# Six decoder layers with windowed attention: the stack's scores, softmax, attention product and engine orders written anew

## The edit

Only the stack is changed. The scores of all 16 heads are made in one go, and the 64 products are ordered so that neighbours use eight different places of the array (two groups of rows by four groups of columns), writing two PSUM banks. Mask, maximum, difference, sum and reciprocal of the softmax each become one instruction over both banks; so does the square sum of q, and that of k. The attention product is made transposed: the values are the weights and the transposed probabilities move through, so that its result is already what the output projection loads as weights; the transposes of the attention result and two of its four copies are gone. The inverse root takes one ordinary step and one step of higher order in place of three ordinary ones. The copy of x before it is split is gone. Every operation counts on a semaphore of its own, and the programs of all engines are in another order.

```diff
--- before.py
+++ after.py
...
-    xs = sb("xs", [P, 2, D])
-    att = sb("att", [P, INNER])
+    both_scores = banks[:, 4 * 512:6 * 512]
...
+    def rounds(body):
+        for it in range(-1, NIT + 3):
+            for j in range(GPB):
+                body(it, j, GPB * it + j)
...
+            def scores(t):
+                if not on(t):
+                    return
+                bank_turn(4, "dif", t + 1)
+                bank_turn(5, "dif", t + 1)
+                pe.wait_ge(s["qT_r"], 2 * t + 2)
+                pe.wait_ge(s["kT_r"], 2 * t + 2)
+                pe.nop(nofuse=True)
+                j = t % GPB
+                for c in range(4):
+                    for half_w in range(2):
+                        for par in range(2):
+                            for wpar in range(2):
+                                for hp in range(2):
+                                    pair, w = 2 * c + par, 2 * half_w + wpar
+                                    r = slice(64 * hp, 64 * hp + 64)
+                                    o = 64 * par + WIN * wpar
+                                    last = pe.matmul(
+                                        bank[4 + hp][o:o + WIN, P * c + 64 * half_w:P * c + 64 * half_w + 64],
+                                        qT[r, pair, WIN * w:WIN * w + WIN],
+                                        kT[r, pair, P * j + WIN * w:P * j + WIN * w + 64],
+                                        start=True, stop=True)
+                last.then_inc(s["sc"], 1)
...
+            def attend(t):
+                if not on(t):
+                    return
+                to = (6, 5)
+                bank_turn(to[0], "av_r", 2 * t + 1)
+                bank_turn(to[1], "av_r", 2 * t + 2)
+                need(pe, s["nr"], roots_to(t + 2))
+                pe.wait_ge(s["pT_r"], 2 * t + 2)
+                pe.wait_ge(s["v_r"], 2 * t + 2)
+                need_shifted(pe, t)
+                pe.nop(nofuse=True)
+                j = t % GPB
+                for pair in range(PAIRS):
+                    for wpar in range(2):
+                        for half_w in range(2):
+                            for hp in range(2):
+                                r = slice(64 * half_w, 64 * half_w + 64)
+                                v = (v_own if wpar else v_back)[r, j, DH * (2 * pair + hp):DH * (2 * pair + hp + 1)]
+                                q0 = 64 * (pair % 2) + WIN * wpar
+                                last = pe.matmul(
+                                    bank[to[half_w]][64 * hp:64 * hp + 64, 64 * pair + WIN * wpar:64 * pair + WIN * wpar + WIN],
+                                    v, pT[r, 4 * hp + pair // 2, q0:q0 + WIN], start=True, stop=True)
+                last.then_inc(s["av"], 1)
...
+            def body(it, j, t):
+                transpose_x(t + 2)
+                transpose_prob(t - 3, 1)
+                project(t, 2)
+                project(t, 3)
+                if j == 0:
+                    ffn_value(it - 3, 2)
+                if j == 3:
+                    ffn_gate(it - 2, 2)
+                if j == 1:
+                    ffn_out(it - 3)
+                transpose_q(t - 1, 0)
+                transpose_q(t - 1, 1)
+                if j == 2:
+                    ffn_gate(it - 2, 0)
+                if j == 1:
+                    ffn_transpose(it - 2)
+                attend(t - 3)
+                project(t, 4)
+                project(t, 5)
+                if j == 3:
+                    ffn_value(it - 2, 1)
+                if j == 2:
+                    ffn_gate(it - 2, 1)
+                transpose_k(t - 1, 0)
+                if j == 1:
+                    ffn_value(it - 2, 0)
+                project(t + 1, 0)
+                transpose_k(t - 1, 1)
+                project(t + 1, 1)
+                out_proj(t - 3)
+                transpose_prob(t - 2, 0)
+                scores(t - 1)
...
+            def copy_x(t):
+                if not on(t):
+                    return
+                need(act, s["xt_p"], t - 1)
+                if t % GPB == 0:
+                    need(act, s["fadd"], t // GPB - BATCH + 1)
+                act.copy(xs_part[:, t % 2, 0, :], stream[:, slot(t), :]).then_inc(s["xs_r"], 1)
...
+            def store_att(t, half_w):
+                if not on(t):
+                    return
+                act.wait_ge(s["av"], t + 1)
+                need(act, s["wo_p"], t)
+                act.copy(attT[:, :, 64 * half_w:64 * half_w + 64],
+                         bank[(6, 5)[half_w]][:, :].rearrange("p (c t) -> p c t", t=64)).then_inc(s["av_r"], 1)
...
+            def body(it, j, t):
+                if j == 1:
+                    store_value(it - 3, 2)
+                store_q(t - 2, 0)
+                store_q(t - 2, 1)
+                if j == 2:
+                    ffn_normT(it - 2)
+                exponentials(t - 3, 0)
+                exponentials(t - 3, 1)
+                if j == 3:
+                    store_gate(it - 2, 0)
+                store_att(t - 4, 0)
+                store_values(t - 1, 0)
+                store_values(t - 1, 1)
+                store_att(t - 4, 1)
+                if j == 0:
+                    store_value(it - 3, 1)
+                if j == 2:
+                    store_value(it - 2, 0)
+                if j == 3:
+                    store_gate(it - 2, 1)
+                squares(t, 0)
+                store_k(t - 2, 0)
+                squares(t, 1)
+                store_k(t - 2, 1)
+                copy_x(t + 2)
+                store_prob(t - 3, 0)
+                shift_x(t + 2)
+                store_prob(t - 3, 1)
+                squares(t, 2)
+                squares(t, 3)
+                if j == 3:
+                    store_gate(it - 2, 2)
...
+            def body(it, j, t):
+                if j == 0:
+                    ffn_product(it - 3, 2)
+                rotate(t, 0)
+                normalise_prob(t - 2, 0)
+                normalise_prob(t - 2, 1)
+                low_x(t + 3)
+                normalise(t, 0)
+                if j == 0:
+                    normalise_ffn(it - 2)
+                rotate(t, 1)
+                if j == 2:
+                    ffn_product(it - 2, 0)
+                normalise(t, 1)
+                if j == 3:
+                    ffn_product(it - 2, 1)
+                if j == 0:
+                    low_ffn(it - 2)
...
+            def square_sum(t, kind):
+                if not on(t):
+                    return
+                dve.wait_ge(s["sqr"], 4 * t + 2 * kind + 2)
+                dve.tensor_reduce(ssq[:, t % 2, HEADS * kind:HEADS * (kind + 1)],
+                                  sq[:, :, :].rearrange("p n (h d) -> p (n h) d", d=DH), AX.X, ALU.add).then_inc(s["red"], 1)
...
+            def root_step(t, n):
+                if not roots_on(t):
+                    return
+                row = norm_row(t)
+                lo = 0 if on(t) else NROOT
+                hi = NROOT + (GPB if row is not None else 0)
+                w, u, c, y = root_w[:, lo:hi], root_t[:, lo:hi], root_c[:, lo:hi], nrm[:, t % 2, lo:hi]
+                done = CHAIN * (roots_to(t) - 1)
+                if n == 0:
+                    need(dve, s["av_r"], 2 * min(t - 3, TILES - 1) + 1)
+                    if row is not None:
+                        dve.wait_ge(s["mv"], GPB * (row + 1))
+                        ins = dve.tensor_scalar(root_w[:, NROOT:], mv[:, :, 1], LN_EPS, None, ALU.add)
+                    if on(t):
+                        dve.wait_ge(s["red"], 2 * t + 2)
+                        ins = dve.tensor_scalar(root_w[:, 0:NROOT], ssq[:, t % 2, :], 1e-24, None, ALU.max)
+                else:
+                    dve.wait_ge(s["root"], done + n)
+                if n == 1:
+                    if on(t):
+                        need(dve, s["kn"], t - 1)
+                        need(dve, s["qn"], t - 1)
+                    if row is not None:
+                        need(dve, s["f3"], row)
+                    ins = rsqrt_guess(dve, y, w)
+                elif 2 <= n <= 4:
+                    ins = rsqrt_step_psum(dve, n - 2, y, w, u)
+                elif n == 5:
+                    ins = dve.tensor_tensor(u, w, y, ALU.mult)
+                elif n == 6:
+                    ins = dve.tensor_tensor(u, u, y, ALU.mult)
+                elif n == 7:
+                    ins = dve.tensor_scalar(c, u, 0.375, -1.25, ALU.mult, ALU.add)
+                elif n == 8:
+                    ins = dve.tensor_tensor(u, u, c, ALU.mult)
+                elif n == 9:
+                    ins = dve.scalar_tensor_tensor(out=y, in0=u, scalar=1.875, in1=y, op0=ALU.add, op1=ALU.mult)
+                ins.then_inc(s["nr" if n == CHAIN else "root"], 1)
...
+            def score_mask(t):
+                if not on(t):
+                    return
+                dve.wait_ge(s["sc"], t + 1)
+                x = both_scores.rearrange("p (c s) -> p c s", s=P)
```

(196 more changed lines are left out.)

765 lines of the change are left out of this document (202 added, 563 removed).

## The program it belongs to

```python
def local_attention(q, k, v):            # windows of 32 queries; each sees its own and the previous 32 keys
    ...
    sim = jnp.einsum('bhwie,bhwje->bhwij', bq, bk2) * QK_SCALE
    sim = jnp.where(mask, -jnp.finfo(sim.dtype).max, sim)
    attn = jax.nn.softmax(sim, -1)
    out = jnp.einsum('bhwij,bhwje->bhwie', attn, bv2)
...
def attn_layer(x, Wqkv, qs, ksc, Wo):
    q, k, v = jnp.split(x @ Wqkv, 3, -1)   # 16 heads of 64
    q = l2norm(q) * qs                     # and k likewise
    q = q * cos * scale + rotate_half(q) * sin * scale
    ...
    return local_attention(q, k, v) @ Wo
...
for i in range(DEPTH):                     # DEPTH = 6
    x = attn_layer(shift_tokens(x), ...) + x
    x = ffn_layer(shift_tokens(x), ...) + x
```

## Baseline

| what | value |
|---|---|
| time, median of 3 | 1967.76 us (1967.69 to 1970.95) |
| the profiled execution | 1971.39 us, its span 1969.6 us |
| TensorE matmul busy | 1818.7 us, 92% |
| VectorE busy | 1573.3 us, 80% |
| GpSimd busy | 1350.1 us, 69% |
| ScalarE busy | 1308.9 us, 66% |
| mean granted TensorE clock | 0.967 |
| chain that ended last, by engine | VectorE 34%, TensorE 25%, issue 14%, ScalarE 11% |

### Its profile

How to read it: one execution, slowest core, us unless ns; L and a number is a source line. 1 busy time by engine, 2 the same in 40 slices (tenths; PEclk the granted TensorE clock), 3 DMA queues, 4 the chain that set the end, 5 groups by cost and what they waited for, 6 DMA issues and landing times.

```text
span 1969.6 us, 80089 instructions
## 1 busy us (share of the span) xinstructions
PE 1818.7 (92%) x33495; PEld 1469.0 (75%) x33495; DVE 1573.3 (80%) x3990; ACT 1308.9 (66%) x2569; POOL 1350.1 (69%) x971
## 2 busy tenths in 40 slices
PE   6588679999999999999999999999999999999984
PEld 4455458888888788788778878887887878788873
DVE  5687689988887888888788888878888887888831
ACT  4356456677767767766777776777777677767751
POOL 4255467768777777876777777677777767777731
PEclk8689899999999999999999999999999999999995
DMA  3555111113111113111112112131111132121101
GB/s 113 217 183 174 34 42 32 38 38 90 46 39 39 50 38 101 35 48 45 40 57 77 48 30 55 33 104 33 48 37 42 38 101 51 32 56 29 32 19 48
DMA packets 81097, 118.65 MB, mean 60 GB/s; under 512 B 41643, under 2 KB 55140, under 8 KB 80612
## 3 DMA queue, kind: packets, MB, share of 16 engines
q1 hardware_dynamic: 80162, 113.27, 19.7%
q10 hardware_dynamic: 578, 0.26, 0.1%
HBM read 38.72 MB, written 21.32 MB: 30 GB/s over the span
## 4 chain that ended last, share of the span: by engine, by line
DVE 34%; PE 25%; issue 14%; ACT 11%; POOL 2%; ACTq 0%; SPq 0%; DMA 0%; POOLq 0%; DVEq 0%
DVE qk_s L1649 8%; DVE qk_c L1638 7%; DVE ssq L1661 6%; DVE banks L1605 4%; PE banks L1125 3%; PE banks L1210 3%; PE banks L1166 3%; PE banks L1232 3%; DVE sdif L1615 2%; PE banks L1117 2%; PE banks L1249 2%; ACT prob L1362 2%; ACT qT L1345 2%; ACT f_h L1395 2%; ACT sq L1373 2%
## 5 line engine op out<-in xcount | busy, mean ns | idle before, releaser
L1470 POOL TENSOR_TENSOR qk_c<-qk_c,nrm 128x1024 f32<-128x1024 f32 x192 | 362.6, 1905 | 406.7 <-DVE nrm L131 406.7
L1518 POOL TENSOR_TENSOR qk_c<-qk_c,qk_s 128x1024 f32<-128x1024 f32 x192 | 452.2, 2378 | 8.0 <-DVE qk_s L1649 8.0
L1373 ACT ACTIVATE sq<-banks 128x512 f32<-128x512 f32 x384 | 232.6, 606 | 152.7 <-PE banks L1251 149.1
L1638 DVE TENSOR_TENSOR qk_c<-banks,rot 128x512 f32<-128x512 f32 x384 | 262.2, 683 | 67.0 <-ACT sq L1373 60.6
L1249 PE MATMUL banks<-high,xT 128*128 128x512 f32 x576 | 280.3, 487 | 32.7 <-DVE qk_s L1649 26.8
L1649 DVE TENSOR_TENSOR qk_s<-banks,rot 128x512 f32<-128x512 f32 x384 | 261.2, 680 | 0.0
L1661 DVE TENSOR_REDUCE ssq<-sq 128x8 f32<-128x512 f32 x384 | 259.2, 675 | 0.0
L1166 PEld LDWEIGHTS banks<-kT,qT 64*32 64x32 f32 x12288 | 181.6, 107 | 70.4 <-issue 70.4
L1251 PE MATMUL banks<-high,xT 128*128 128x512 f32 x576 | 228.7, 397 | 0.0
L1250 PE MATMUL banks<-low,xT 128*128 128x512 f32 x576 | 226.6, 393 | 0.0
L1210 PEld LDWEIGHTS banks<-v_back,pT 64*32 64x32 f32 x6144 | 187.5, 106 | 49.4 <-issue 49.2
(11 more groups left out here) (154 smaller groups left out, 3849.4 us busy)
## 6 DMA issues: line engine op xcount, KB each, us to landing
v_back<-v_own SPq DMA_DIRECT2D x96, 384.0 KB, 3.7
front_raw<-in_L_ffn_Wqkv_dram SPq DMA_DIRECT2D x18, 512.0 KB, 5.5
v_back<-v_own SPq DMA_DIRECT2D x72, 128.0 KB, 2.4
w_high<-high SPq DMA_DIRECT2D x15, 512.0 KB, 2.7
w_low<-low SPq DMA_DIRECT2D x15, 512.0 KB, 4.1
high<-w_high SPq DMA_DIRECT2D x15, 512.0 KB, 3.8
low<-w_low SPq DMA_DIRECT2D x15, 512.0 KB, 5.7
wo<-in_L_ffn_Wo_dram SPq DMA_DIRECT2D x6, 512.0 KB, 6.5
```

The source lines that it names most:

```text
L1373: act.activation(sq[:, n % 2, :], bank[n % 2][:, :], ACT.Square).then_inc(s["sqr"], 1)
L1470: pool.tensor_tensor(x, x, bcast(nrm[:, q.par(-1), HEADS * kind:HEADS * (kind + 1)], 2, DH), ALU.mult).then_inc(s["qkn"], 1)
L1518: pool.tensor_tensor(x, x, qk_s[:, kind, :], ALU.add).then_inc(s["rotd"], 1)
L1638: dve.tensor_tensor(qk_c[:, q.par(0), kind, 512 * half:512 * half + 512].rearrange("p (h d) -> p h d", d=DH), bank[n % 2][:, :].rearrange( ...
```

## Timing with the edit

Change in run time: -7.0%.

The kernel takes 1832.47 us (median of 4, 1828.11 to 1834.9) against 1969.36 us for the kernel before on the same chip: ratio 0.9302, 95% interval 0.928 to 0.9323. It is 137 us faster; 1812 us were predicted. The profiled execution took 1832.27 us, its span 1830.5 us.

What follows compares the result with a forecast made beforehand. TensorE was taken to set the pace, VectorE close behind: 2.4 us less TensorE work a tile, period 17.4 to about 15.8 us, so 1.6 us on some 97 tiles, 155 us, giving 1812 us, between 1740 and 1885.

Steps and rivals of the forecast that it cites:

- TensorE sets the pace before: Middle of the stack, kernel before: TensorE's matmuls busy 391 of 400 us, VectorE 338; a tile takes 17.4 us.
- What TensorE is relieved of: TensorE, per tile: transposes, scores, attention product and starts together save about 2.4 us, leaving it needing near 15.0.
- the starts: Scores and attention on TensorE: one start each instead of two saves 0.6 of 1.3 us issue idle before weight loads.
- the estimate of 0.3 to 0.6: Scores on TensorE, 2.2 us a tile: neighbours using eight places overlap better, saving 0.3 to 0.6 us.
- VectorE as the second limit: VectorE stays busy near 14.5 us a tile, of 14.7 before, a second limit close behind TensorE.
- Merging: VectorE: six merged pairs and one root step less save perhaps 0.6 us, part given back through direct dependences.
- The period: Middle of the stack: about 15.8 us a tile, TensorE and VectorE both waiting a little.
- 1.6 us off every tile: Saving of 1.6 us on some 97 tiles, 155 us; front, fill and end stay as they are.
- The strongest way to a slower end: Long VectorE program in series with TensorE's scores and projections: 18 us a tile, about 2025 us; chance of slower 0.10.

## Looking back

### Why the prediction was right, and where its reasons were wrong

**The main cause.** The kernel is 137 us faster because TensorE has less to do in a tile (its products are busy for 15.1 us and not 17.0) and because the new order on all engines turns most of that into time. Three things put back into the new kernel, one at a time, show it: the TensorE time of the dropped transposes (1.05 us a tile) costs 71 us, scores that use four places of the array and not eight (0.4 us a tile) cost 27 us, and crowding the feed-forward products again (four in one step of a row; the old order had five), with no work added, costs 40 us. In both cases with added work, about 0.7 of each added microsecond shows (71 of 101, 27 of 38). Less work alone does not do it: with 0.78 us of transposes a tile left out of the kernel before, 75 us of TensorE time, it gained 5 us.

The three sum to 138 us, but that is no proof that nothing else counts: they were not put back together. What the change takes from VectorE and ScalarE (a shorter inverse root, fewer copies) was not put back at all, nor was the wait of VectorE's inverse root for a copy of the attention result, which was 15.7/23 = 0.7 us a tile before and is nearly gone.

**"TensorE sets the pace before" was wrong.** It was read from 391 of 400 us busy. In two of four steps of a row the period was 15.4 to 15.6 us, with VectorE idle for 1.4 us only. In the step with five feed-forward jobs, 19.9 us, TensorE handed one PSUM bank back and forth with ScalarE; there the transposes only filled the time in which ScalarE reads a gate product and applies its function (GELU). The profile's matmul ends are modelled, so a wait between pipelined products can look busy: with 6 x 0.13 x 4 = 3.1 us of transposes a row left out, TensorE's busy time fell by 1.6 us only (67.7 to 66.1), in a row that still took 69.3. The Trainium skill (Perfetto Trace Analysis, Identifying the Most-Contended Engine) says that TensorE's matmul busy share is no good measure of how near its limit it is, since pipelined instructions look smaller in a trace. This trace agrees that the share misleads, but the other way round: TensorE looked busy for 98% of the stretch, and 75 us of work taken off it gave 5 us. The chain of waits that ended last said so as well: VectorE 34%, TensorE 25%. In the new kernel TensorE makes 68% of that chain.

**What TensorE is relieved of: the work right, the starts not.** Forecast were about 1.8 us a tile less work and 0.6 us less idle time ahead of weight loads, 2.4 us together. Measured are 17.0 - 15.1 = 1.9 us less work. The transposes gave the 1.1 us that were read, the scores 0.7, a little above the estimate of 0.3 to 0.6, and the attention product 0.2 of 0.3 (2.33 to 2.14 us a tile). The idle time ahead of the weight loads of scores and attention went only from 29.2/23 = 1.3 to 23.8/25 = 0.95 us a tile, and new idle time arose elsewhere.

**VectorE as the second limit: right.** Forecast 14.5 us a tile, measured 14.6. Merging was to save 0.6 us before losses; mask, maximum and difference take 3.65 us as three dependent instructions over 1024 elements and took 3.6 as six over 512. Leaving the mask out of the new kernel, 1.25 us a tile, gained 57 of 120 us, so both engines hold it; whether through VectorE's load or through the longer way from scores to the release of their banks was not separated.

**The period: 15.8 us forecast, 16.0 measured.** One cost that was missed is the load of the output weights at each change of layer. The output projection now runs one step earlier than before, and the load still starts where it did. TensorE waits for it five times, 21.5 us in all. Its timeline at one of them, after the wait:

```profile
1057.74 3.49 PE L1181 MATMUL banks<-wo,attT 128*128 128x128 f32 x16 [4.22 <-DMA wo<-in_L_ffn_Wo_dram]
```

The five rows that hold such a wait take 68 to 69 us on average, the others 62 to 63, by where a row is cut, so it costs some 25 to 35 us; the forecast was too low by 20. Before, rows of the middle took 69 to 70 us whether the layer changed in them or not, and TensorE never waited for these weights. The earlier load was not tried, so what it would give is not shown.

**How near the forecast came is partly luck.** It took 1.6 us off every tile as if TensorE's saved time showed by itself, which in the old order it did not (5 of 75 us). It named the new order only as a danger; that order is what lets the saved time count. By steps the gain is not spread either: of 5.4 us a row, 5.2 lie in the one step that had held five feed-forward products. And the forecast had neither the wait for the output weights, which took some of the gain back, nor the stops of TensorE told at the end, whose price was not measured.

**The strongest way to a slower end** was that the long VectorE program would stand in series with TensorE. A tile did not come to the 18 us that were feared: it takes 16.0, with VectorE idle for 0.7 to 1.5 us in three of the four steps. That orders can do this is shown by the two changes of order tried in the kernel before: the exponentials later cost 6.5%, the feed-forward jobs in other steps 2.9%.

**What stays open** is which moves of the new order make TensorE's time count. Crowding the feed-forward products undoes 40 us of it; neither order put into the old kernel reproduced it, and both brought waits of their own.

### What to carry to other kernels

Before putting a price on work taken from an engine that looks full, cut the profile into the steps of the program and see in which of them anything else waits for that engine; a busy share of 98% was worth 5 us of 75. In a software pipeline, price a new order and the saved work together: a microsecond of TensorE was worth 0.07 in the old order and 0.7 in the new. When a stage moves one step earlier, move the load of its weights as well; here it stayed, and TensorE waited 21.5 us for it.

### What the runs showed of the hardware

**TensorE stopped within long runs of small products, most likely for its instructions.** After, 36 idle stretches of 0.8 us and more, 55.5 us together from 300 to 1750 us, end with nothing that the profile shows; before there is none. 23 of them lie between two records of an attention or score product. One of them, three records ahead of the end of an attention product (timeline of TensorE, after):

```profile
1176.73 0.31 PE L1168 MATMUL banks<-pT,v_own 64*64 64x32 f32 x5
1178.96 0.30 PE L1168 MATMUL banks<-pT,v_own 64*64 64x32 f32 x3 [1.92 <-issue]
```

No semaphore stands between those records. The DMA queue 8 of the profile carries instructions (packets, MB, share of the DMA engines; first before, then after):

```profile
q8 instruction: 268, 4.39, 0.9%
```

```profile
q8 instruction: 262, 4.29, 0.9%
```

Its packets go with TensorE's products, 268 for 33495 and 262 for 32727, and with the time of the dropped transposes put back it is 268 for 33495 again. In the kernel after, 31 of the 36 stretches end 1.2 to 1.7 us after one of these packets has landed; only 8% of all instants lie so. In the stop above, the packet was under way from 1176.0 to 1177.4 us. So the supply of instructions is the likely cause; no run changed it. Before, the products ran in two halves with a projection between them; after, all 128 records, two for each of 64 products, run in one go. Whether that is why the supply falls behind was not tried. Halves are no full guard: with the feed-forward jobs of the old kernel in other steps there are four such stops, of 0.8 to 0.9 us, all four 1.4 to 1.5 us behind a packet. Crowding the feed-forward products in the new kernel raised them to 61 stretches, 75.9 us, 43 of them behind a packet in the same way.

**A wait of 4.2 us cost TensorE its clock for the work behind it.** Busy time and clock around the wait for the output weights, after:

```profile
1053.50:1057.70 4.20, 0.01 (x1) 0.00 (x0) 1.54 (x4) 1.27 (x4) 2.80 (x3) 0.96 0.74 191
1057.70:1061.00 3.30, 3.26 (x16) 3.29 (x17) 0.00 (x0) 0.00 (x0) 3.16 (x2) 0.53 0.02 5
1061.00:1064.00 3.00, 3.00 (x143) 2.70 (x142) 2.73 (x4) 1.09 (x3) 1.80 (x2) 1.00 0.02 5
```

After 4.2 us idle the granted clock was 0.53, about the lower level of 1.2 GHz, for the 3.3 us of the output projection, and 1.00 after it. The projection took 3.49 us there and 1.95 us elsewhere. Behind all five such waits the granted clock was 0.50 to 0.58 over 3.3 us. The shorter stop of 1.92 us shown above was followed by the lower level too: 0.50 from 1180.4 to 1183.4 us.

**Eight places of the array against four**, in the same kernel otherwise: 1.5 against 1.9 us for the 64 score products of a tile. The attention product did not get cheaper in proportion with 32 moving columns in place of 64: TensorE is busy with it for 53.5/25 = 2.14 us a tile after and 54.9/23.5 = 2.33 before.
